# Graph attention on eight cores: biases without matmuls, chunks in the first half quad, and the first pair moved per graph

### Which function is being tuned?

```python
def gnn(x, encoding_bias, Wq, Wk, Wv, bv, Wo, bo):      # x: 128 graphs x 128 nodes x 384, float32
    q = (x @ Wq.T).reshape(B, N, 12, 32)
    k = (x @ Wk.T).reshape(B, N, 12, 32)
    v = (x @ Wv.T + bv).reshape(B, N, 12, 32)
    a = einsum('bnhd,bmhd->bhnm', q, k) * 384 ** -0.5 + encoding_bias[:, None, :, :]
    a = where(all(a == 0, axis=-1)[..., None], -inf, a)
    a = nan_to_num(softmax(a, axis=-1))
    o = einsum('bhnm,bmhd->bnhd', a, v).reshape(B, N, 384)
    return o @ Wo.T + bo

out = layernorm(x + gnn(x, adj, Wq, Wk, Wv, bv, Wo, bo), axis=-1)
```

### Which lines change?

The two bias matmuls per graph are gone. `bv` is brought to all partitions once by a broadcast transfer, and VectorE adds it where it copies V from PSUM, in place of ScalarE's copy. For the output, a transfer fills `x_sb` (now two tiles of four graphs) with `bo`, and a second transfer, issued by GpSimd, adds x onto it in place. The first half quad's xT comes as three transfers, each with its own semaphore, split in three pieces. The blocks of the first pair are moved per graph. Graphs 12 and 13 go through VectorE's block turns and the moves, so that TensorE transposes graphs 14 and 15 only. The low parts of Wo come from GpSimd in place of VectorE. For graphs 0 to 13, one reciprocal, one factor product and one test per graph take the place of two each. There are 8 warm-up matmuls in place of 12, and all orders of calls and bank tables are new.

```diff
-WARM_UP = 12
+WARM_UP = 8
-LAST_TURNED = 12
+LAST_TURNED = 14
-        x_sb = [sb(f"x_sb{p}", [P, HIDDEN]) for p in range(RING)]
+        x_sb = [sb(f"x_sb{p}", [P, QUAD, HIDDEN]) for p in range(2)]
-        bias_rows = sb("bias_rows", [P, 2 * HIDDEN], f32r)
+        bv_sb = sb("bv_sb", [P, HIDDEN])
...
+            def load_bv():
+                sp.dma_start(bv_sb[:, :], biases[:, 0:HIDDEN].broadcast_to([P, HIDDEN])).then_inc(bv_loaded, 16)
+            def load_first_xT(c):
+                sp.dma_start(xT_raw[:, 0, c, :], xT[0, 0, :, c, :]).then_inc(first_loaded[c], 16)
...
+            def place_bo(q):
+                if q >= 2:
+                    sp.wait_ge(y_done, QUAD * (q - 1))
+                sp.dma_start(x_sb[q % 2][:, :, :],
+                             biases[:, HIDDEN:2 * HIDDEN].unsqueeze(1).broadcast_to([P, QUAD, HIDDEN]))\
+                  .then_inc(bo_placed[q % 2], 16)
...
+            def move_graph(g):
+                sp.wait_ge(turned_done, 2 * (g + 1))
+                done = (first_moved, moved[0])[g]
+                for nb in range(BLOCKS):
+                    for mb in range(BLOCKS):
+                        sp.dma_start(pT[0][BLOCK * mb:BLOCK * (mb + 1), nb, g, :, :],
+                                     turned[0][BLOCK * nb:BLOCK * (nb + 1), mb, g, :, :]).then_inc(done, 16)
...
 # project_v
-                nc.tensor.matmul(bank[:, 0:HIDDEN], ones[:, 0:P], bias_rows[:, 0:HIDDEN], start=True, stop=False)
-                    nc.tensor.matmul(bank[:, 0:HIDDEN], x_hi, w_hi[:, part_cols(V_PART, c)], start=False, stop=False)
+                    nc.tensor.matmul(bank[:, 0:HIDDEN], x_hi, w_hi[:, part_cols(V_PART, c)], start=(c == 0), stop=False)
 # project_out
-                nc.tensor.matmul(bank[:, 0:HIDDEN], ones[:, 0:P], bias_rows[:, HIDDEN:2 * HIDDEN], start=True,
-                                 stop=False)
...
 # scalar
-            def keep_v(t):
-                act.wait_ge(v_psum, t + 1)
-                nc.scalar.activation(v_sb[t % RING][:, :], turn_bank[V_BANK[t]][:, 0:HIDDEN], ACT.Copy)\
-                    .then_inc(v_done, 1)
 # vector
+            def keep_v(t):
+                dve.wait_ge(v_psum, t + 1)
+                dve.wait_ge(bv_loaded, 16)
+                nc.vector.tensor_tensor(v_sb[t % V_RING][:, :], turn_bank[V_BANK[t]][:, 0:HIDDEN], bv_sb[:, :], ALU.add)\
+                    .then_inc(v_done, 1)
+            def invert_sums(t):
+                dve.wait_ge(exp_done, ROWS * (t + 1))
+                nc.vector.reciprocal(factors[t % 2][:, :, 0], row_sum[t % PROB_BUFS][:, :]).then_inc(inv_done, 2)
+            def row_factors(t):
+                dve.wait_ge(live_done, 2 * (t + 1))
+                nc.vector.tensor_reduce(row_scale[t % 2][:, :], factors[t % 2][:, :, :], AX.X, ALU.mult)\
+                    .then_inc(scale_done, 2)
 # gpsimd
+            def vo_lo(part):
+                pool.wait_ge(w_hi_done, part + 1)
+                nc.gpsimd.tensor_tensor(w_lo[:, part_span(part)], staging[:, part_span(part)],
+                                        w_hi[:, part_span(part)].bitcast(f32), ALU.subtract).then_inc(vo_lo_done, 1)
+            def add_x(q):
+                pool.wait_ge(bo_placed[q % 2], 16 * (q // 2 + 1))
+                nc.gpsimd.dma_start(x_sb[q % 2][:, :, :], x[q, :, :, :], accum_op=ALU.add).then_inc(x_added[q % 2], 16)
...
```

More of the change, by code:

```diff
@@ L77, in attention_kernel @@
         qkT = [sb(f"qkT{p}", [P, QK, TOK]) for p in range(2)]
-        v_sb = [sb(f"v_sb{p}", [P, HIDDEN]) for p in range(RING)]
+        v_sb = [sb(f"v_sb{p}", [P, HIDDEN]) for p in range(V_RING)]
         neg_a = [sb(f"neg_a{p}", [P, HEADS, N]) for p in range(NEG_BUFS)]
@@ L116, in attention_kernel @@
         w_loaded = [sem(f"w_loaded{part}") for part in range(QK + 2)]
-        bias_loaded = sem("bias_loaded")
+        bv_loaded = sem("bv_loaded")
+        first_loaded = [sem(f"first_loaded{c}") for c in range(CHUNKS)]
+        first_hi_done = sem("first_hi_done")
         xT_loaded = [sem(f"xT_loaded{h}") for h in range(HALVES)]
-        x_loaded = [sem(f"x_loaded{p}") for p in range(RING)]
+        bo_placed = [sem(f"bo_placed{p}") for p in range(2)]
+        x_added = [sem(f"x_added{p}") for p in range(2)]
         adj_loaded = [sem(f"adj_loaded{p}") for p in range(2)]
+        first_moved = sem("first_moved")
         moved = [sem(f"moved{p}") for p in range(2)]
@@ L162, in attention_kernel, with w_lo_ready, hi_ready @@
         out_done = sem("out_done")
+        def w_lo_ready(part):
+            return (vo_lo_done, 1) if part == O_PART else (w_lo_done, part + 1)
+        def hi_ready(q, h):
+            return (first_hi_done, CHUNKS) if q == h == 0 else (xT_hi_done, HALVES * q + h)
         def lo_ready(q, h):
[L167 removed]
+            return (first_lo_done, CHUNKS + h) if q == 0 else (xT_lo_done, HALVES * (q - 1) + h + 1)
         def tokens(group):
@@ L184, in load_weights @@
                 w = wqk[part, :, :] if part < QK else (wv if part == V_PART else wo)[:, :]
+                if part == V_PART:
+                    sp.wait_ge(xT_loaded[1], 16)
                 sp.dma_start(staging[:, part_span(part)], w).then_inc(w_loaded[part], 16)
[L187 to L190, removed]
+            def load_bv():
+                sp.dma_start(bv_sb[:, :], biases[:, 0:HIDDEN].broadcast_to([P, HIDDEN])).then_inc(bv_loaded, 16)
+            def load_first_xT(c):
+                sp.dma_start(xT_raw[:, 0, c, :], xT[0, 0, :, c, :]).then_inc(first_loaded[c], 16)
             def load_xT(q, h):
@@ L219, in store @@
                 sp.dma_start(out[t, :, :], y_sb[t % RING][:, :]).then_inc(out_stored[t % RING], 16)
-            load_weights(0); load_xT(0, 0)
+            load_first_xT(0); load_weights(0); load_first_xT(1); load_first_xT(2)
             for k in range(1, 6):
                 load_weights(k)
[L224 to L235, removed]
+            load_xT(0, 1); load_adj(0); load_bv(); load_weights(6); load_xT(1, 0); load_xT(1, 1)
+            load_weights(7); load_adj(1); load_xT(2, 0); place_bo(0); place_bo(1); load_xT(2, 1)
+            move_graph(0); load_adj(2); move_graph(1); load_xT(3, 0); load_xT(3, 1); move(1); store(0)
+            move(2); store(1); load_adj(3); place_bo(2); move(3); store(2); store(3); move(4); store(4)
+            move(5); place_bo(3); store(5); move(6)
+            for k in range(6, 16):
                 store(k)
             for b in range(RING):
-                sp.wait_ge(out_stored[b], 16 * QUADS)
+                sp.wait_ge(out_stored[b], 16 * ((BATCH - 1 - b) // RING + 1))
         @block.tensor
@@ L348, in _ @@
             for _ in range(WARM_UP):
-                nc.tensor.matmul(turn_bank[0][:, :], ones[:, 0:P], ones[:, :], start=True, stop=True)
+                nc.tensor.matmul(turn_bank[0][:, :], ones[:, :], ones[:, :].unsqueeze(1).broadcast_to([P, QUAD, P]),
+                                 start=True, stop=True)
             for k in range(0, 6):
                 project_qk(0, k)
-            scores(0)
-            for k in range(0, 6):
+            project_qk(1, 0); scores(0)
+            for k in range(1, 4):
@@ L364, in _ @@
[L364 to L378, removed]
@@ L379, in _ @@
-            for k in range(0, 4):
+            scores(1); project_qk(1, 4); project_qk(1, 5); project_v(0); project_qk(2, 0); scores(2)
+            project_qk(2, 1); project_v(1); scores(3)
+            for k in range(2, 6):
+                project_qk(2, k)
+            project_v(2); scores(4); project_v(3); attend(0); project_v(4); scores(5); project_out(0)
+            project_qk(3, 0); project_qk(3, 1); scores(6); project_qk(3, 2); attend(1); project_v(5)
+            project_qk(3, 3); project_out(1); scores(7); project_qk(3, 4); project_qk(3, 5); attend(2)
@@ new lines, in _ @@
+            attend(3); scores(8); project_v(6); project_out(2); project_out(3); project_v(7); scores(9)
+            attend(4); project_v(8); attend(5); scores(10); project_qk(4, 0); project_qk(4, 1)
+            project_out(4); scores(11); project_qk(4, 2); project_out(5)
+            for k in range(3, 6):
+                project_qk(4, k)
+            project_v(9); scores(12); attend(6); attend(7); project_v(10); scores(13); project_out(6)
+            project_out(7); attend(8); scores(14); project_out(8); project_v(11); project_v(12)
@@ L380, in _ @@
+            attend(9); project_v(13); project_out(9); attend(10); project_v(14); project_out(10)
+            scores(15); attend(11); project_v(15); project_out(11); transpose_probs(14, 0)
+            transpose_probs(14, 1); attend(12); transpose_probs(14, 2); transpose_probs(14, 3)
+            attend(13); project_out(12); transpose_probs(15, 0); project_out(13)
+            for k in range(1, 4):
                 transpose_probs(15, k)
@@ L451, in normalise @@
                     .then_inc(out_done, 1)
-            keep_w_hi(0); keep_xT_hi(0, 0); keep_w_hi(1); keep_w_hi(2); keep_qk(0, 0); keep_w_hi(3)
```

(135 more changed lines are left out.)

219 lines of the change are left out of this document (82 added, 137 removed).

### What does the profiler show before the change?

One profiled execution on the slowest core, in us unless ns is written; L12 is line 12 of the kernel. 1 busy time (PEld: TensorE's weight loads), 2 busy tenths in 40 slices (PEclk: granted clock), 3 DMA queues, 4 the chain that ended last, 5 costly groups with the idle time before them and its releaser, 6 DMA issues.

```text
span 159.1 us, 4720 instructions; the slowest of 8 cores (157.0 to 159.1 us)
## 1 busy us (share of the span) xinstructions
PE 148.7 (93%) x1418; PEld 129.3 (81%) x1418; DVE 123.7 (78%) x596; ACT 131.1 (82%) x496; POOL 110.3 (69%) x142
## 2 busy tenths in 40 slices
PE   6896999999999899999999999999999979999950
PEld 5696999978789778889889988778989859899840
DVE  0362959769688999989988899998999768995370
ACT  4376898889999797599999987988899879998711
POOL 4000478978998969946979989886779783994221
PEclk9999999999999999999999999999999999999995
DMA  4994095420564665785667166576676484411102
GB/s 131 213 295 170 20 295 202 114 90 0 138 157 109 196 147 124 170 238 142 150 184 176 27 161 157 135 223 152 157 173 159 115 220 150 135 49 49 54 0 99
DMA packets 12124, 22.58 MB, mean 142 GB/s; under 512 B 2370, under 2 KB 7234, under 8 KB 12100
## 3 DMA queue, kind: packets, MB, share of 16 engines
q1 hardware_dynamic: 12100, 22.30, 52.3%
HBM read 9.71 MB, written 3.15 MB: 81 GB/s over the span
## 4 chain that ended last, share of the span: by engine, by line
PE 73%; SPq 9%; DMA 7%; DVE 4%; ACT 3%; issue 2%; POOL 0%; POOLq 0%; DVEq 0%; ACTq 0%
PE turn_bank L324 8%; PE turn_bank L253 8%; PE turn_bank L261 7%; PE turn_bank L257 7%; PE score_bank L292 7%; SPq L213 6%; PE turn_bank L339 5%; PE turn_bank L343 5%; PE turn_bank L340 5%; DMA probs<-biases_dram 5%; PE turn_bank L277 4%; PE turn_bank L276 4%; PE turn_bank L280 4%; PE turn_bank L307 4%; PE turn_bank L333 2%; DMA pT<-staging 2%
## 5 line engine op out<-in xcount | busy, mean ns | idle before, releaser
L425 ACT ACTIVATE probs<-neg_a,fold 128x128 f32<-128x128 f32 x192 | 74.3, 392 | 2.7 <-DVE fold L535 2.4
L692 POOL TENSOR_TENSOR probs<-probs,row_scale 128x768 f32<-128x768 f32 x31 | 45.4, 1470 | 5.3 <-DVE row_scale L556 5.2
L678 POOL TENSOR_TENSOR fold<-neg_a 128x384 f32<-128x384 f32 x32 | 33.3, 1047 | 19.9 <-DVE fold L535 19.8
L535 DVE CUSTOM_DVE_ANT_0 neg_a<-score_bank,adj_sb 128x128 f32<-128x128 f32 x192 | 43.5, 285 | 4.6 <-PE score_bank L292 4.0
L425 ACT ACTIVATION_READ_ACCUMULATOR probs<-neg_a,fold 128x1 f32 x192 | 36.6, 190 | 0.0
L573 DVE STREAM_TRANSPOSE staging<-probs 128x768 f32<-128x768 f32 x24 | 23.0, 968 | 0.7 <-POOL probs L692 0.7
L253 PE MATMUL turn_bank<-xT_hi,w_hi 128*128 128x512 f32 (+1 forms) x90 | 22.6, 359 | 0.7 <-issue 0.7
L261 PE MATMUL turn_bank<-xT_lo,w_hi 128*128 128x512 f32 (+1 forms) x90 | 22.0, 352 | 0.0
L257 PE MATMUL turn_bank<-xT_hi,w_lo 128*128 128x512 f32 (+1 forms) x90 | 21.9, 351 | 0.0
L406 ACT ACTIVATE qkT<-turn_bank 128x512 f32<-128x512 f32 (+1 forms) x30 | 14.8, 502 | 4.9 <-PE turn_bank L261 4.6
L543 DVE TENSOR_REDUCE abs_sum<-fold 128x6 f32<-128x390 f32 x32 | 17.2, 539 | 1.4 <-POOL fold L678 1.3
(11 more groups left out here) (49 smaller groups left out, 266.3 us busy)
## 6 DMA issues: line engine op xcount, KB each, us to landing
pT<-staging SPq DMA_DIRECT2D x96, 96.0 KB, 2.2
xT_raw<-xT_dram SPq DMA_DIRECT2D x8, 384.0 KB, 4.6
x_sb<-x_dram SPq DMA_DIRECT2D x16, 192.0 KB, 3.5
out_dram<-y_sb SPq DMA_DIRECT2D x16, 192.0 KB, 2.2
staging<-wqk_dram SPq DMA_DIRECT2D x6, 192.0 KB, 6.2
adj_sb<-adj_dram SPq DMA_DIRECT2D x4, 256.0 KB, 6.1
staging<-wv_dram SPq DMA_DIRECT2D x1, 576.0 KB, 9.0
staging<-wo_dram SPq DMA_DIRECT2D x1, 576.0 KB, 6.4
```

Of the source, the lines that this page charges most:

```text
L425: last = nc.scalar.activation(probs[t % PROB_BUFS][:, u, :], neg_a[t % NEG_BUFS][:, u, :], ACT.Exp, bias=fold[t % NEG_BUFS][:, u, N // 2:N ...
L535: last = nc.vector.tensor_tensor_reduce(out=neg_a[t % NEG_BUFS][:, u, :], in0=score_bank[:, r, c * N:(c + 1) * N], in1=adj_sb[q % 2][:, b, ...
L678: nc.gpsimd.tensor_tensor(fold[t % NEG_BUFS][:, u, 0:N // 2], neg_a[t % NEG_BUFS][:, u, 0:N // 2], neg_a[t % NEG_BUFS][:, u, N // 2:N], AL ...
L692: nc.gpsimd.tensor_tensor(probs[t % PROB_BUFS][:, u, :], probs[t % PROB_BUFS][:, u, :], row_scale[t % 2][:, u].unsqueeze(2).broadcast_to([ ...
```

### How fast was the old version?

| what | value |
|---|---|
| time, median of 3 runs | 160.93 us (160.32 to 160.97) |
| time of the profiled execution | 161.44 us |
| span of its slowest core | 159.1 us (all cores 157.0 to 159.1) |
| TensorE matmul busy | 148.7 us, 93% |
| VectorE busy | 123.7 us, 78% |
| ScalarE busy | 131.1 us, 82% |
| GpSimd busy | 110.3 us, 69% |
| chain that ended last | PE 73%, SPq 9%, DMA 7%, DVE 4%, ACT 3% |
| moved by DMA | 22.58 MB, hardware queue 52.3% |

### Did it help?

The edit cost 11.5% of the run time.

The changed kernel takes 179.58 us (178.34 to 180.1) against 160.68 us before: a ratio of 1.115, interval 1.111 to 1.119. It is 18.9 us slower, where 152.5 us was forecast.

The account below looks back on a forecast made before the run. The prediction took TensorE to bound the kernel. Savings of 11.2 us together led to 149.7 us; with about 3 us given back for new waits it predicted 152.5 us, range 148.5 to 157.5.

Parts of the forecast that it names:

- TensorE bounds the kernel, and work taken out of its queue shows nearly one for one: TensorE's queue, busy 148.7 of 159.1 us: removing 32 bias matmuls at 0.18 us each was to save 5.8 us.
- 24 transposes are 3.0 us: Graphs 12 and 13 no longer transposed by TensorE: 24 transposes at 0.124 us each were to save 3.0 us.
- The first scores' wait of 1.4 us goes, and the chunks may give 1 us: Kernel start: the wait for ScalarE, held by the bias transfer, saves 1.4 us; first half quad in chunks about 1 more.
- VectorE gets 8.8 and 3.9 us more: VectorE's added work: sixteen copies of V, 8.8 us, and four block turns, 3.9 us; merging and moving give part back.
- The case for the slower side: VectorE sets the pace: 12.7 us atop 123.7 busy, about 27 idle us staying, about 164 us; slower overall had chance 0.07.
- About 3 us back for new waits: Fuller transfer queues, and graphs 12 and 13 waiting for moves near the end, were to cost about 3 us.

### Why was the prediction wrong?

The forecast was 152.5 us from 160.9, and 179.6 us came. The main cause of the outcome is the new way of bringing bo and x into SBUF. Per quad, a transfer of 768 KB fills the tile with bo, reading one HBM row of 1.5 KB 512 times, and a second one adds x. With x loaded plainly, without fill and accumulation (and so without bo in the result), the kernel took 160.7 us in place of 179.6, the same as before the change. Of these 18.9 us, 12.5 belong to the repeated source row alone: with the fill reading 512 different rows, all else equal, it took 167.1 us. The other 6.4 us belong to the fill's bytes, the accumulating transfer and its issuing together, which no run parts.

How it costs: the fills held the DMA engines at low throughput (2.86 MB at 130 GB/s from 26 to 48 us on the slowest core, 4.61 MB at 209 GB/s with the rows spread out), and what was queued behind came late. The transfers that put the first two graphs' blocks in place landed 5.2 us after their issue at the median, against 2.3 us with the rows spread out. Near 50 us TensorE stood still for 9.2 us (5.3 us or more on every core), against 3.8 us with the rows spread out (1.0 to 2.5 us on the seven other cores). The store of graph 5, issued right behind the last fill, landed after 10.7 us, where 2.1 is usual, and held VectorE for 7.1 us and TensorE for 6.0. With the rows spread out it landed after 8.5 us and TensorE waited 4.3 us on the slowest core, while on the seven others it landed after 5.0 to 6.9 us and TensorE waited at most 2.4 us. Behind both stops the granted clock fell (0.68 from 50 to 66 us, 0.85 from 136 to 150 us), so the matmuls that were left ran longer as well. It was not GpSimd's wait of 20.5 us for the fills, although that is the longest for any transfer: with GpSimd's issues moved to where the fills have landed, the wait fell to 1.0 us, TensorE stood still 9.3 us for the blocks at the same place, and the kernel took 178.8 us.

Point by point:

- "TensorE bounds the kernel, and work taken out of its queue shows nearly one for one": wrong. With the 32 bias matmuls alone taken out of the kernel before, it took 158.4 us, 1.7 us less in place of the 5.8 us summed. Each was worth 0.14 us of TensorE's busy time and not 0.18, 4.5 us together by the medians of the eight cores, and new waits took back most of that. The chain of the slowest core then ran 27% through SyncE's issuing, which points to it as the next limit. 93% busy and 73% of the chain told what ended last, and not how close the next limit stood.
- "24 transposes are 3.0 us": not tried by itself. Each pair taken off TensorE gives SyncE 16 more issues at 0.58 us.
- "The first scores' wait of 1.4 us goes, and the chunks may give 1 us": the wait for the bias rows went, but before the change it was 1.4 us on the slowest core only and 0.5 us on the seven others. The first scores started at 16.0 to 17.9 us on the eight cores, in place of 14.0 to 15.3. With the first half quad whole and 12 warm-ups (x loaded plainly in both), the kernel was 2.2 us faster. The term had the wrong sign.
- "VectorE gets 8.8 and 3.9 us more": sized well. The copies of V took 0.55 us and the block turns 0.96 us each. Merging reciprocals and factors and moving a weight part gave 7.6 us of these 12.7 back, where the forecast put no number: VectorE is busy 128.8 us, and not 123.7 + 12.7 = 136.4. It set no pace: with half as many move issues the kernel took 156.6 us with VectorE at 127.6 us busy. The case for the slower side, a kernel of 164 us because VectorE sets the pace, had the wrong mechanism.
- "About 3 us back for new waits", which was to cover the fuller transfer queues: this is the step that failed by most. The fills, the accumulation and what they held up cost 18.9 us. The prediction named the fill and priced neither its bytes nor its issues nor its source. (The terms add up to 152.7 us; 152.5 was written.)

Of the 8.2 us between the 160.7 us with x loaded plainly and the 152.5 forecast, undoing the start gave 2.2 us and moving the blocks of six pairs in half as many transfers gave 4.1 us, each tried alone against 160.7 (2.0 and 3.4 us by the ratios). Whether the two add up was not tried, and 2 to 3 us stay without a cause that was shown.

On SyncE's issuing: the Trainium skill, "DMA: Bandwidth & Descriptors", section "Issuing engines are not separate DMA queues", calls the time to initiate a transfer usually small beside the transfer itself. Here it is not. A block move of 96 KB lands 2.3 us after its issue and takes 0.58 us to issue, and sixteen in a row take some 10 us; the measurement decides.

### What carries over to other kernels?

Price a new transfer in three ways: its bytes, its issues on the queue that sends it, and what stands behind it in that queue. A fill of 768 KB that nobody awaits soon still delays the small transfer issued next. Don't broadcast a small HBM row many hundred times where time counts: a replicated source of the same bytes saved 12.5 us here, and leaving fill and accumulation out altogether saved 6.4 more. Before counting removed matmuls one for one, look for the engine or queue that comes next; a run with the work simply left out shows how much of it comes through (1.7 of 5.8 us here).

### What was not expected of the hardware?

- Reading one 1.5 KB row of HBM over and over is slow. With the fills the same in bytes and pieces, the hardware queue held the 16 DMA engines for 18% to 38% of a 22 us window for each MB, against 14% to 16% with different rows, and it was more on each of the eight cores. That the cause lies in the memory rather than in the DMA engines is my reading, and no run shows it.
- With a first load of 384 KB split into three, ScalarE started on the last third at 8.2 us on the slowest core and at 6 to 7.2 us on the seven others. In the kernel before it started on the whole of it at 4.6 to 5.5 us on all eight. The transfer of the first weights also changed its place, and no run parts the two.
- SyncE's issue of one block move took 0.58 us at the median for 48 or for 96 KB, and 0.62 us for 192 KB. Per move in a row it was 9.84/16 = 0.62 us for 96 KB and 6.05/8 = 0.76 us for 192 KB; issuing grows less than the bytes.
